# A metaformer block on one core: the split of the second norm's reciprocal deviation goes from VectorE to POOL

**Trace summary.** How to read it: one execution, slowest core, us unless ns; L and a number is a source line. 1 busy time by engine, 2 the same in 40 slices (tenths; PEclk the granted TensorE clock), 3 DMA queues, 4 the chain that set the end, 5 groups by cost and what they waited for, 6 DMA issues and landing times.

```text
span 1569.4 us, 34571 instructions
## 1 busy us (share of the span) xinstructions
PE 1473.2 (94%) x9237; PEld 581.0 (37%) x9237; DVE 1364.4 (87%) x4540; ACT 1042.6 (66%) x1663; POOL 671.5 (43%) x2180
## 2 busy tenths in 40 slices
PE   6888847879999999999999999999999999999998
PEld 2333312323343333343333333434333333333333
DVE  3888870589999999999999999999999999999996
ACT  4777725757777777777777777777777676655554
POOL 1544520554444444444444444444444444444410
PEclk8999965979999999999999999999999999999999
DMA  5888847768888888888888888888888888666565
GB/s 150 273 278 276 273 153 204 192 181 254 289 264 280 268 275 275 271 276 273 281 267 276 269 276 272 274 271 278 269 278 268 278 272 260 230 203 210 191 223 198
DMA packets 189920, 394.23 MB, mean 251 GB/s; under 512 B 29360, under 2 KB 160800, under 8 KB 189728
## 3 DMA queue, kind: packets, MB, share of 16 engines
q1 hardware_dynamic: 188608, 391.22, 77.1%
q10 hardware_dynamic: 1120, 0.80, 0.2%
HBM read 284.11 MB, written 54.59 MB: 216 GB/s over the span
## 4 chain that ended last, share of the span: by engine, by line
PE 81%; DVE 6%; issue 5%; POOL 5%; SPq 1%; ACT 1%; DMA 0%; POOLq 0%; DVEq 0%; ACTq 0%
PE z L761 24%; PE bank L775 23%; PE bank L688 7%; PE bank L527 6%; PE bank L725 5%; PE bank L542 4%; PE bank L534 4%; PE bank L772 3%; PE z L527 2%; PE bank L744 1%; POOL rtz L1353 1%; POOL rtz L1354 1%; POOL rtz L1352 1%; POOL prt L1355 1%; DVE x1t L1062 1%
## 5 line engine op out<-in xcount | busy, mean ns | idle before, releaser
L921 ACT ACTIVATE z<-z,b1s 128x896 f32<-128x896 f32 x448 | 421.0, 977 | 94.7 <-PE z L761 94.5
L1199 DVE TENSOR_TENSOR hs<-z,cbc 128x896 f32<-128x896 f32 x448 | 466.0, 1082 | 9.2 <-ACT z L921 9.0
L775 PE MATMUL bank<-hs,w2s 128*64 128x448 f32 x1792 | 403.5, 551 | 0.0
L761 PE MATMUL z<-u,w1s 64*128 64x448 f32 x1792 | 401.1, 565 | 1.4 <-DVE hs L1199 1.3
L761 PEld LDWEIGHTS z<-u,w1s 64*128 64x128 f32 x1792 | 153.7, 186 | 190.5 <-issue 117.9
L1391 POOL COPY cs<-cs 112x192 bf16<-112x192 bf16 x112 | 38.9, 347 | 372.0 <-DVE cs L1279 372.0
L901 ACT ACTIVATE stat<-bank 128x448 f32<-128x448 f32 x109 | 59.2, 543 | 182.2 <-PE bank L527 182.2
L775 PEld LDWEIGHTS bank<-hs,w2s 128*64 128x64 f32 x1792 | 107.8, 135 | 153.8 <-issue 126.9
L1352 POOL TENSOR_TENSOR rtz<-rt 112x8 f32<-112x8 f32 x336 | 66.9, 199 | 196.3 <-DVE rt L1180 178.8
L1399 POOL TENSOR_TENSOR x1t<-yr,xin 128x448 f32<-128x448 f32 x112 | 127.5, 1138 | 41.7 <-POOL rt L1355 29.4
L1405 POOL TENSOR_TENSOR x1t<-x1t,u 128x448 f32<-128x448 f32 x112 | 127.7, 1140 | 2.9 <-DVE u L1189 2.8
(11 more groups left out here) (151 smaller groups left out, 2589.7 us busy)
## 6 DMA issues: line engine op xcount, KB each, us to landing
cbc<-c_scratch SPq DMA_DIRECT2D x448, 448.0 KB, 5.5
xs<-sg SPq DMA_DIRECT2D x448, 116.0 KB, 3.1
xin<-in_x_dram SPq DMA_DIRECT2D x168, 224.0 KB, 5.4
vt<-v_scratch SPq DMA_DIRECT2D x112, 224.0 KB, 5.7
out_dram<-ob SPq DMA_DIRECT2D x112, 224.0 KB, 3.9
v_scratch<-x1t SPq DMA_DIRECT2D x77, 224.0 KB, 3.0
xs<-in_x_dram SPq DMA_DIRECT2D x56, 224.0 KB, 3.8
v_scratch<-xc SPq DMA_DIRECT2D x35, 224.0 KB, 2.9
```

The costliest lines, as they stand in the source:

```text
L761: pe.matmul(bank[2 * (m % 2) + i][:, :CH], w1s[rows, m * 128:(m + 1) * 128], u[rows, k, :], start=True, stop=True).then_inc(z_ps, 1)
L775: mm = pe.matmul(rows[i], w2s[:, m, :], hs[:, m, i, :], start=False, stop=(m == EP - 1))
L921: nc.scalar.activation(hidden, hidden, ACT.Gelu, bias=b1s[:, m:m + 1]).then_inc(h_done, 1)
L1199: nc.vector.tensor_tensor(hs[:, m, :, :], z[:, 2 * (m % 2):2 * (m % 2) + 2, 0:CH], cbc[:, b, m, :, :], ALU.mult).then_inc(s_done, 1)
```

**Starting point.**

| what | value |
|---|---|
| time, median of 3 runs | 1570.84 us (1570.57 to 1570.91) |
| the profiled execution's own time | 1571.18 us |
| its span | 1569.4 us |
| TensorE (PE) matmuls busy | 1473.2 us, 94% |
| VectorE (DVE) busy | 1364.4 us, 87% |
| ScalarE (ACT) busy | 1042.6 us, 66% |
| POOL busy | 671.5 us, 43% |
| chain that ended last, by engine | PE 81%, DVE 6%, issue 5%, POOL 5% |

**Reference program.**

```python
def _ln_t(v, eps=1e-05):
    m = jnp.mean(v, axis=-1, keepdims=True)
    s = jnp.var(v, axis=-1, keepdims=True)
    return (v - m) / jnp.sqrt(s + eps)

x = x + _L0_conv_ref(_ln_c(x), gamma, beta_bn, W, b)
t = _to_tokens(x)
t = t + _L0_ffn_ref(_ln_t(t), router_w, w1, b1, w2, b2)   # out = tokens + sum of the top 2 of 8 experts
x = _from_tokens(t, x)
```

**Change tried.**

`split_rstd` is issued by POOL in place of VectorE, with the same operations and the same semaphores. POOL runs its four steps one after the other at the beginning of its slot, ahead of `copy_parts`; VectorE ran them between its routing steps. `take_variance`, which writes ahead of the next chunk's `rt`, waits for the last part of the split in place of the Newton steps.

```diff
@@ VectorE
-            def split_rstd(p, k, n):
-                g = 7 * p.n + k
-                b = (p.r + k + RPART + COMB) % 2
-                part = [cs[:, b, :, R_ROW + x] for x in range(3)]
-                if n == 1:
-                    dve.wait_ge(rstd_done, g + 1)
-                    wait(dve, ct_ps, g - RSTD + BPART)
-                    ins = nc.vector.tensor_copy(part[0], rt[:])
-                else:
-                    dve.wait_ge(r_split[n - 2], g + 1)
-                if n == 2:
-                    ins = nc.vector.tensor_tensor(rl[:], rt[:], part[0], ALU.subtract)
-                elif n == 3:
-                    ins = nc.vector.tensor_copy(part[1], rl[:])
-                elif n == 4:
-                    ins = nc.vector.tensor_tensor(part[2], rl[:], part[1], ALU.subtract)
-                ins.then_inc(r_split[n - 1], 1)
...
             def take_variance(p, k):
                 g = 7 * p.n + k
                 dve.wait_ge(stat_ps, g - RSTD + MAG)
-                wait(dve, rstd_done, g)
+                wait(dve, r_split[-1], g)
...
                     second_half(1)
-                    rstd_step(1)
                     second_half(2)
-                    rstd_step(2)
                     second_half(3)
-                    rstd_step(3)
                     second_half(4)
-                    rstd_step(4)
                     second_half(5)
@@ POOL
+            def split_rstd(p, k, n):
...
+                if n == 1:
+                    pool.wait_ge(rstd_done, g + 1)
+                    wait(pool, ct_ps, g - RSTD + BPART)
+                    ins = nc.gpsimd.tensor_copy(part[0], rt[:])
+                else:
+                    pool.wait_ge(r_split[n - 2], g + 1)
+                if n == 2:
+                    ins = nc.gpsimd.tensor_tensor(rl[:], rt[:], part[0], ALU.subtract)
+                elif n == 3:
+                    ins = nc.gpsimd.tensor_copy(part[1], rl[:])
+                elif n == 4:
+                    ins = nc.gpsimd.tensor_tensor(part[2], rl[:], part[1], ALU.subtract)
+                ins.then_inc(r_split[n - 1], 1)
+
             def step(tau):
                 for j in range(NCH):
+                    for n in range(1, 5):
+                        on(tau, j, RPART, lambda p, k: split_rstd(p, k, n))
                     copy_parts(tau, j)
                     on(tau, j, NORM, add_u)
                     on(tau, j, RSTD, rstd)
```

More of the change, by code:

```diff
@@ L1300, in box_step @@
                             split_box(tau + BOX_AHEAD, n)
-                    def rstd_step(n):
-                        on(tau, j, RPART, lambda p, k: split_rstd(p, k, n))
                     second_half(1)
-                    rstd_step(1)
                     second_half(2)
-                    rstd_step(2)
                     second_half(3)
-                    rstd_step(3)
                     second_half(4)
-                    rstd_step(4)
                     second_half(5)
@@ L1411, in rstd @@
                 rsqrt_steps(rt[:], rtz[:, 0:NT * 2], nvar[:, 0:NT * 2], c15[:, 0:NT * 2], NEWTON * (2 * NP + g), rstd_done)
+            def split_rstd(p, k, n):
+                g = 7 * p.n + k
+                b = (p.r + k + RPART + COMB) % 2
+                part = [cs[:, b, :, R_ROW + x] for x in range(3)]
+                if n == 1:
[11 more added lines that the diff above has]
+                ins.then_inc(r_split[n - 1], 1)
             def step(tau):
                 for j in range(NCH):
+                    for n in range(1, 5):
+                        on(tau, j, RPART, lambda p, k: split_rstd(p, k, n))
                     copy_parts(tau, j)
```

**Outcome.** Run time stayed within half a per cent, down by 0.25%.

| what | before | after |
|---|---|---|
| time, median of 9 runs each | 1570.84 us (1569.88 to 1571.55) | 1567.18 us (1565.79 to 1567.96) |
| ratio, with its 95% interval | | 0.9975 (0.9966 to 0.9983) |
| span of the profiled execution | 1569.4 us | 1564.8 us |
| first and last GELU of the expert layers begin | 343.7 and 1562.1 us | 339.0 and 1557.5 us |
| from the first to the last GELU | 1218.4 us | 1218.5 us |

The account below looks back on a forecast made before the run. TensorE was taken to bound the steady part, so the terms there summed to 0, and the fill was expected to cost under 1 us. The forecast was 1571.0 us, no change that counts, with a range from 1566.5 to 1575.5.

Parts of the forecast that it names:

- TensorE sets the pace in the steady part: Steady part of the second stage: TensorE's matmuls cover 348.73 of 350 us, leaving 1.27 us for anything else.
- the sum there is 0: Steady part: VectorE's lighter load and POOL's added operations together change the time by 0.
- the split filled gaps of VectorE's chain: Steady slots: dependent routing steps start 0.26 us apart with or without a split operation between, so the chain hardly gets shorter.
- VectorE's busy time was to fall by about 0.7 us a slot: VectorE, each of 112 slots: four small operations leave it, cutting busy time by about 0.7 us a slot.
- four operations on POOL cost about 1.1 us a slot: POOL: four operations at 0.28 us each go into its 3.2 us wait at the copy, about 2 us remaining.
- POOL could cost up to 7.7 us in the fill: Some seven filling slots: if POOL bounded them, up to 7 x 1.1 = 7.7 us; under 1 expected.
- VectorE's relief was less likely to shorten it: Fill or drain: a gain needs VectorE's lighter load to shorten them, held less likely; faster by over 0.2% had chance 0.12.
- this side: Whole kernel: the outcome of being faster by over 0.2%, given a chance of 0.12.

**Why the prediction was wrong: right on the steady slots, wrong on the fill.**

The prediction was 1571.0 us and no change; the measured time is 1567.18 us against 1570.84 us, ratio 0.9975 (0.9966 to 0.9983). The main cause lies in the three filling slots that have routing but no expert layers yet. There VectorE's list held the split, which waits for the last of POOL's Newton steps for the reciprocal deviation, ahead of VectorE's multiply and of most of its routing. With the split on POOL, these run beside the Newton steps. The three slots took 27.48 us before and 23.43 us after. Two runs show that it is the order and not the engine: with the split left on VectorE and moved behind routing step 8 in the seven slots ahead of the first expert layers alone, the kernel took 1567.01 us; with the split on POOL and only VectorE's wait for the Newton steps put back in those seven slots, it took 1571.84 us (the kernel before beside both: 1571.37 us). A third shows that it is not the work: with four such operations put back on VectorE on a constant, without the wait, the kernel took 1567.44 us (the kernel before beside it: 1571.09 us). In all seven kernels of this case the three slots take 27.1 to 27.5 us where VectorE's multiply stands behind that wait, and 23.1 to 23.4 us where it does not.

Point by point:

- That TensorE sets the pace in the steady part, and that the sum there is 0: held. From the first GELU to the last it took 1218.4 us before and 1218.5 us after.
- That the split filled gaps of VectorE's chain, which hardly gets shorter without it: held. The routing steps stay about 0.26 us apart. The size beside it was off: VectorE's busy time was to fall by about 0.7 us a slot, the length of the four operations added up, and it fell by 4.1 us in 350 us, about 0.13 us a slot, as these operations ran while their neighbours did. Nothing in the time hung on this term.
- That four operations on POOL cost about 1.1 us a slot and go into its wait: held in the steady part. In a slot at 1006 us they took from 1006.55 to 1007.65 us, and POOL's wait ahead of the copy fell from 3.2 to 2.1 us.
- That POOL could cost up to 7.7 us in the fill, likely under 1, and that VectorE's relief was less likely to shorten it: this step failed. The cost was of the forecast size: from the slot at 282 us to the one at 315 us the four of these kernels with the split on POOL took 34.1 to 34.3 us, the three with it on VectorE 33.2 to 33.5 us. What was missed is what followed, because the fill was priced by POOL's added work alone, and the wait of VectorE that the move takes away was put at nothing. What counts there is the loop: Newton steps on POOL, split, multiply and routing on VectorE, the next chunk's variance on VectorE, the next Newton steps. The leg from the last Newton step to the variance fell from 3.86 to 2.60 us in the second of the three slots, and by 4.11 us over the three. The chances gave this side 0.12, and the row that carries it was in the trace of the kernel before: VectorE stood for 1.29 us at the split's first step in each of those slots.

TensorE's clock moved along with it and does not explain the three slots. From 315 to 345 us the granted clock was 0.68 before and 0.88 after; in the kernel before it was 0.50, the lower level of 1.2 GHz, from 320 to 330 us, after 5 us in which TensorE was busy for 1.34 us. But in the three slots neither VectorE nor POOL waits for TensorE in either trace, but for one wait of 0.3 us before with no releaser shown. And two kernels with the same granted clock of 0.77 from 315 to 337 us came out on either side: with the four operations put back on a constant the three slots took 23.44 us, with the wait put back in the seven slots 27.19 us. The clock has a part at the end of the fill. In the changed kernel the expert matmuls begin 3.87 us earlier than before and the first GELU 4.7 us earlier, as the first eight matmuls took 1.77 us, at a granted clock of 1.00 (2.4 GHz), in place of 3.36 us, at 0.50 (1.2 GHz). The row of the kernel before, then that of the changed one:

```profile
341.74 3.36 PE L761 MATMUL z<-u,w1s 64*128 64x448 f32 x8
```

```profile
337.87 1.77 PE L761 MATMUL z<-u,w1s 64*128 64x448 f32 x8
```

It is not needed for the gain: with the later order in the fill alone these eight took 3.13 us, and the first GELU came 4.4 us earlier all the same.

VectorE's subtraction in the split took 1.10 us in these slots, beside POOL's addition of 1.13 us, where its usual time is 0.16 us. The Trainium skill's page "SBUF — State Buffer", section "Who interferes with whom", says that a VectorE instruction with two inputs in SBUF contends with a POOL instruction that reads SBUF; the trace agrees, with 1.10 against 0.16 us. It gives next to nothing of the gain: in the changed kernel a routing step stands beside the same addition for 1.03 us in its place.

**What to carry to other kernels.**

An operation that waits can cost what stands behind it in its engine's list, not only its own time: before pricing a move between engines, look at what the moved wait held back, in each stage. Where the steady part is bound by another engine, price the filling and the drain by the loop that closes there, and ask the trace for the waits of the engine that is relieved. To gain it here, no move was needed: with the split left on VectorE at a later place in its list, in the filling slots alone, the kernel took 1567.01 us.

**What the runs showed that was not expected.**

The steady part looked bound by TensorE without a gap, yet it has one wait that VectorE's order sets, once in seven slots, at TensorE's turn of the sums behind the box filter: 3.1 us in all before and 4.0 us in the changed kernel. With the split left on VectorE but later in its list in all slots it was 7.8 us, and the stretch from the first GELU to the last grew by 4.9 us; this gave back all that the fill had gained, and the kernel took 1571.59 us against 1571.09 us of the kernel before beside it. A median that does not move can hold two effects of 4 to 5 us each.

A one-input operation is drawn out beside a POOL addition as well (`x1t<-x1t,u`, 1.13 us): in the fill of the changed kernel VectorE's shift of 112x8 values (`rti`, from 315 to 340 us) took 1368 ns, where its mean in the kernel before was 164 ns from 500 to 1500 us. In the fill of the kernel before, it was the operation behind it (`nvar`) that took 1.44 us beside that addition, in two of the three slots. The row of the changed kernel:

```profile
L1155 DVE TENSOR_SCALAR rti<-var 112x8 int32<-112x8 int32 x3 | 4.1, 1368 | 0.0
```
